# A feature-interaction tower: shifts dealt in pairs of chunks, weights loaded in another order, the first stores in two steps

**Profile.** The page is one execution under the profiler, slowest core; times in us unless marked ns, Lnnn a source line. Parts: engine busy times, 40 slices in busy tenths (PEclk is TensorE's granted clock), DMA queues, the critical chain, the costliest instruction groups (busy, mean ns, idle before and its releaser), DMA issues.

```text
span 660.1 us, 11975 instructions
## 1 busy us (share of the span) xinstructions
PE 625.4 (95%) x2825; PEld 494.2 (75%) x2825; DVE 531.9 (81%) x1198; ACT 500.6 (76%) x1601; POOL 491.0 (74%) x462
## 2 busy tenths in 40 slices
PE   0499799999999999999999999999999999999998
PEld 0167577777879777787879787887879787887767
DVE  1568868988884898989994898989994898989950
ACT  2257768988874798988884798988884798988951
POOL 6758898988888888988888888988888868350000
PEclk9999989999999999999999999999999999999999
DMA  6656440403113040403123040403123040000000
GB/s 213 151 154 215 127 129 4 130 4 79 56 32 104 10 125 3 131 3 97 37 46 89 9 126 3 129 5 89 45 43 91 7 125 2 0 1 0 1 0 1
DMA packets 57087, 43.20 MB, mean 65 GB/s; under 512 B 37269, under 2 KB 40202, under 8 KB 56901
## 3 DMA queue, kind: packets, MB, share of 16 engines
q1 hardware_dynamic: 51467, 40.54, 21.0%
q0 software_dynamic: 5120, 1.29, 2.6%
q10 hardware_dynamic: 442, 0.80, 0.4%
HBM read 40.67 MB, written 1.94 MB: 65 GB/s over the span
## 4 chain that ended last, share of the span: by engine, by line
PE 80%; POOL 12%; issue 4%; DMA 1%; ACTq 1%; DVE 0%; ACT 0%; SPq 0%; POOLq 0%
PE bank L540 19%; PE bank L542 18%; PE bank L541 18%; POOL emb L385 6%; PE g_ps L563 5%; PE g_ps L553 4%; POOL pairs L257 3%; PE x_ps L495 3%; PE x_ps L501 3%; PE x_ps L502 3%; PE x_ps L503 3%; POOL pair_low L424 2%; POOL pair_high L422 1%; PE turn_ps L480 1%; DMA emb<-in_tables,ids_all 1%
## 5 line engine op out<-in xcount | busy, mean ns | idle before, releaser
L698 ACT ACTIVATE terms<-bank,x_tokens 128x128 f32<-128x128 f32 x1472 | 459.6, 510 | 104.4 <-PE bank L542 94.6
L540 PE MATMUL bank<-w_high,x_high 128*128 128x512 f32 (+1 forms) x640 | 274.8, 429 | 1.1 <-DVE x_low L833 1.0
L870 DVE SCALAR_TENSOR_TENSOR chain<-bank,x_tokens,chain 128x128 f32<-128x128 f32 x768 | 218.8, 343 | 37.9 <-PE bank L542 36.5
L542 PE MATMUL bank<-w_high,x_low 128*128 128x512 f32 (+1 forms) x640 | 249.2, 389 | 0.0
L541 PE MATMUL bank<-w_low,x_high 128*128 128x512 f32 (+1 forms) x640 | 248.9, 389 | 0.0
L849 DVE TENSOR_REDUCE x<-terms 128x64 f32<-128x1600 f32 x128 | 231.5, 1809 | 0.4
L540 PEld LDWEIGHTS bank<-w_high,x_high 128*128 128x128 f32 x640 | 120.6, 188 | 35.4 <-issue 5.9
L541 PEld LDWEIGHTS bank<-w_low,x_high 128*128 128x128 f32 x640 | 120.8, 189 | 30.4 <-issue 4.1
L542 PEld LDWEIGHTS bank<-w_high,x_low 128*128 128x128 f32 x640 | 120.2, 188 | 26.0
L385 POOL DMA_INDIRECT emb<-in_tables,ids_block x120 | 115.3, 961 | 31.0 <-issue 27.8
L257 POOL TENSOR_TENSOR pairs<-pairs,firsts 117x512 f32<-117x512 f32 x90 | 116.9, 1300 | 6.3 <-DMA pairs<-x_scratch 5.4
(11 more groups left out here) (61 smaller groups left out, 340.1 us busy)
## 6 DMA issues: line engine op xcount, KB each, us to landing
pairs<-x_scratch SPq DMA_DIRECT2D x93, 234.0 KB
firsts<-x_scratch SPq DMA_DIRECT2D x16, 234.0 KB
w<-in_w SPq DMA_DIRECT2D x4, 624.0 KB, 8.6
fields_twice<-x_scratch SPq DMA_DIRECT2D x32, 78.0 KB
w<-in_w SPq DMA_DIRECT2D x1, 2496.0 KB, 11.3
pairs<-x_scratch SPq DMA_DIRECT2D x31, 78.0 KB
emb<-in_tables,ids_block POOLq DMA_INDIRECT x120, 2.4
x_scratch<-emb SPq DMA_DIRECT2D x16, 72.0 KB, 2.3
```

What stands on the lines that cost most here:

```text
L540: nc.tensor.matmul(ps, high, w1_high[:, ws], start=True, stop=False)
L542: nc.tensor.matmul(ps, low, w1_high[:, ws], start=False, stop=True).then_inc(s_y, 1)
L698: ins = nc.scalar.activation(terms[t % 2][:, :, ACT_FIELDS.index(i)], bank[k % RING][:, S * r:S * (r + 1)], ACT.Copy, scale=x0_tokens[t // ...
L870: ins = nc.vector.scalar_tensor_tensor(sums, block_ps, x0_i, b1_row[:, :] if step == 0 else v, ALU.mult, ALU.add)
```

**Timings so far.**

| what | value |
|---|---|
| median of three runs | 662.0 us (661.7 to 663.52) |
| the profiled execution, its span | 661.89 us, 660.1 us |
| PE busy | 625.4 us, 95% |
| DVE, ACT, POOL busy | 531.9, 500.6, 491.0 us |
| chain that ended last | PE 80%, POOL 12%, issue 4%, DMA 1% |
| PE busy from 0 to 32 us / 32 to 40 us / 40 to 50 us | 7.25 / 6.84 / 9.73 us |
| HBM traffic | 65 GB/s over the span |

**Computes.**

```python
e = stack([tbl_f[ids[:, f]] for f in range(39)], axis=1)      # 512 x 39 x 16
x0 = xk = e
for w, b in ((w0, b0), (w1, b1), (w2, b2)):
    xk = einsum('bid,bjd,ijs->bsd', x0, xk, w.reshape(39, fk, 128)) + b[None, :, None]
    outs.append(xk)
z = sum(concatenate(outs[1:], axis=1), axis=-1)               # 512 x 256
h = maximum(concatenate([z, dense_ctx], 1) @ W_top1 + b_top1, 0)
y = maximum(h @ W_top2 + b_top2, 0) @ W_top3
```

**Patch.** Shifts are dealt anew. Chunk c now holds the shifts c+1, c+7 and c+13 (before: 3c+1, 3c+2, 3c+3), so chunks 2p and 2p+1 read neighbouring rows of the scratch and one DMA loads both, 4 KB in a row. The weights `w0` keep their order in DRAM, go to their places by six DMAs in place of two, and are found through `weights_of`. The four loads of `w1` go out right behind the ids. The stores of a group are four in place of three: the first five gathers to both of their places, then the rest; in the first group the first two stores wait for the first five gathers only. GpSimd adds the table bases for the first group's ids alone before its first gather and the rest behind the first group's gathers. ScalarE splits `w1` first, and issues its share of the first loads after its copies of the context and of `w0`; VectorE forms the first group's products before `w0_low`, and its part of the `w1` split waits until the first group's gathers are written, not landed.

```diff
-STORE_DMAS = 3
-PART_OF_CHUNK = (0, 0, 1, 2, 3, 4, 5)
+STORE_DMAS = 4
+LOAD_CHUNKS = 2
+PART_OF_CHUNK = [c // LOAD_CHUNKS for c in range(CHUNKS)]
...
-        EARLY, LATE = 9, 5
+        EARLY, LATE = 13, 5
...
+        def weights_of(c):
+            return c if c == FULL_CHUNKS else 2 * (c % CHUNK_SHIFTS) + c // CHUNK_SHIFTS
...
-            for c in range(FULL_CHUNKS):
-                if mine[(c + 1) % 2]:
-                    eng.dma_start(pairs[g % 2][:, c, :], rotated(CHUNK_SHIFTS * c + 1, CHUNK_SHIFTS))\
-                        .then_inc(s_load[PART_OF_CHUNK[c]][g % 2], 16)
+            for part in range(PARTS - 1):
+                c = LOAD_CHUNKS * part
+                if mine[(part + 1) % 2]:
+                    eng.dma_start(pairs[g % 2][:, c:c + LOAD_CHUNKS, :],
+                                  bass.AP(x0.tensor, (c + 1) * GROUP, [[GROUP, FIELDS], [FULL_CHUNKS * GROUP, CHUNK_SHIFTS],
+                                                                       [1, LOAD_CHUNKS * GROUP]]))\
+                        .then_inc(s_load[part][g % 2], 16)
...
             sp.dma_start(field_base[:, :], a["field_base"]).then_inc(s_ids, 16)
+            for c in range(SPLITS):
+                cs = slice(SPLIT_COLS * c, SPLIT_COLS * (c + 1))
+                sp.dma_start(w2[:, cs], a["w1"][:, cs]).then_inc(s_w1[c], 16)
             sp.dma_start(ident[:, :], a["ident"]).then_inc(s_early, 16)
-            sp.dma_start(w0_pair[:, 0:FULL_CHUNKS, :], by_field(a["w0_pair"])).then_inc(s_early, 16)
+            for r in range(CHUNK_SHIFTS):
+                sp.dma_start(w0_pair[:, 2 * r:2 * r + 2, :], by_field(a["w0_pair"], r)).then_inc(s_early, 16)
...
-            def store_group(g):
+            def store_first(g):
+                for row in (0, FIELDS):
+                    dst = bass.AP(scratch[g % 2].tensor, row * GROUP, [[D, P], [GATHER_FIELDS * GROUP, WRAP_GATHERS], [1, D]])
...
+            def store_rest(g):
+                for first, count, k in ((WRAP_GATHERS, GATHERS - 1 - WRAP_GATHERS, P), (GATHERS - 1, 1, LAST_GATHER)):
...
+                if starting:
+                    sp.wait_ge(s_gather_first, 16 * WRAP_GATHERS)
+                    store_first(g)
...
+            add_base(slice(0, GATHERS))
             pool.wait_ge(s_ids_sum, 1)
...
             early_gathers(0, range(GATHERS))
+            add_base(slice(GATHERS, BLOCKS * GROUPS * GATHERS))
+            pool.wait_ge(s_ids_sum, 2)
+            pool.sem_inc(s_written, 1)
...
-            act.wait_ge(s_early, 16 * EARLY)
-            nc.scalar.mul(b2_sum[:, :], b2[:, :], float(D)).then_inc(s_b2, 1)
...
             for c in range(SPLITS):
                 split_w1(c)
-            act.wait_ge(s_store[0], 16 * STORE_DMAS)
-            load_group(act, 0, (False, True))
+            act.wait_ge(s_early, 16 * EARLY)
+            nc.scalar.mul(b2_sum[:, :], b2[:, :], float(D)).then_inc(s_b2, 1)
...
             nc.scalar.copy(w0_high[:, :, :], w0_pair[:, 0:FULL_CHUNKS, :]).then_inc(s_w0h, 1)
+            act.wait_ge(s_store[0], 16 * STORE_DMAS)
+            load_group(act, 0, (False, True))
             take_tokens(0, 0)
...
-                    dve.wait_ge(s_gather[0], 16 * GATHERS)
+                    dve.wait_ge(s_written, 1)
...
+            for c in range(CHUNKS):
+                products(nc.vector, 0, 0, c)
             dve.wait_ge(s_w0h, 1)
             nc.vector.tensor_tensor(w0_low[:, :, :], w0_pair[:, 0:FULL_CHUNKS, :], w0_high[:, :, :],
                                     ALU.subtract).then_inc(s_w0l, 1)
-            for c in range(CHUNKS):
-                products(nc.vector, 0, 0, c)
```

More of the change, by code:

```diff
@@ L65 @@
 SPLIT_COLS = FIELDS * S // SPLITS
-STORE_DMAS = 3
-PART_OF_CHUNK = (0, 0, 1, 2, 3, 4, 5)
+STORE_DMAS = 4
+LOAD_CHUNKS = 2
+PART_OF_CHUNK = [c // LOAD_CHUNKS for c in range(CHUNKS)]
 PARTS = PART_OF_CHUNK[-1] + 1
-LOAD_DMAS = [sum(1 + 2 * (c == 0) + 2 * (c == FULL_CHUNKS) for c in range(CHUNKS) if PART_OF_CHUNK[c] == part)
-             for part in range(PARTS)]
+LOAD_DMAS = [1 + 2 * (part == 0) + 2 * (part == PARTS - 1) for part in range(PARTS)]
 SPLIT_CHUNKS = (0, 1, 2, 3, 4, 5)
@@ L190, in dlrm_tower @@
         s_gather = [sem(f"gathered{n}") for n in range(2)]
+        s_gather_first = sem("first_groups_first_gathers")
+        s_written = sem("first_groups_gathers_written")
         s_store = [sem(f"x0_stored{n}") for n in range(2)]
@@ L261, in load_group @@
             x0 = scratch[g % 2]
-            def rotated(shift, count):
-                return bass.AP(x0.tensor, shift * GROUP, [[GROUP, FIELDS], [GROUP, count], [1, GROUP]])
             if mine[0]:
@@ L270, in load_group @@
                     .then_inc(s_load[0][g % 2], 16)
-            for c in range(FULL_CHUNKS):
-                if mine[(c + 1) % 2]:
-                    eng.dma_start(pairs[g % 2][:, c, :], rotated(CHUNK_SHIFTS * c + 1, CHUNK_SHIFTS))\
-                        .then_inc(s_load[PART_OF_CHUNK[c]][g % 2], 16)
-                if c == 0 and mine[0]:
+            for part in range(PARTS - 1):
[5 more added lines that the diff above has]
+                        .then_inc(s_load[part][g % 2], 16)
+                if part == 0 and mine[0]:
                     eng.dma_start(fields_twice[g % 2][0:FIELDS, :], x0[0:FIELDS, :]).then_inc(s_load[0][g % 2], 16)
@@ L279, in load_group @@
                 eng.dma_start(fields_twice[g % 2][FIELDS:LAST_ROWS, :], x0[0:FIELDS, :])\
-                    .then_inc(s_load[PART_OF_CHUNK[FULL_CHUNKS]][g % 2], 16)
+                    .then_inc(s_load[PARTS - 1][g % 2], 16)
             for r, shift in enumerate((SHIFTS - 1, 0)):
-                if mine[r]:
+                if mine[1]:
                     eng.dma_start(pairs[g % 2][FIELDS * r:FIELDS * (r + 1), FULL_CHUNKS, :],
                                   x0[shift:shift + FIELDS, :])\
-                        .then_inc(s_load[PART_OF_CHUNK[FULL_CHUNKS]][g % 2], 16)
+                        .then_inc(s_load[PARTS - 1][g % 2], 16)
         def blocks(eng, body):
@@ L295, in _, with by_field @@
         def _(sp):
-            def by_field(w):
-                return w.rearrange("(r i) c s -> i r (c s)", i=FIELDS)
+            def by_field(w, r):
+                return w[FIELDS * r:FIELDS * (r + 1), :, :].rearrange("i (q c) s -> (i q) (c s)", c=2)
             sp.dma_start(ids_all[:, :], a["ids"]).then_inc(s_ids, 16)
             sp.dma_start(field_base[:, :], a["field_base"]).then_inc(s_ids, 16)
+            for c in range(SPLITS):
+                cs = slice(SPLIT_COLS * c, SPLIT_COLS * (c + 1))
+                sp.dma_start(w2[:, cs], a["w1"][:, cs]).then_inc(s_w1[c], 16)
             sp.dma_start(ident[:, :], a["ident"]).then_inc(s_early, 16)
-            sp.dma_start(w0_pair[:, 0:FULL_CHUNKS, :], by_field(a["w0_pair"])).then_inc(s_early, 16)
-            sp.dma_start(w0_swap[:, 0:FULL_CHUNKS, :], by_field(a["w0_swap"])).then_inc(s_early, 16)
+            for r in range(CHUNK_SHIFTS):
+                sp.dma_start(w0_pair[:, 2 * r:2 * r + 2, :], by_field(a["w0_pair"], r)).then_inc(s_early, 16)
+            for r in range(CHUNK_SHIFTS):
+                sp.dma_start(w0_swap[:, 2 * r:2 * r + 2, :], by_field(a["w0_swap"], r)).then_inc(s_early, 16)
             sp.dma_start(w0_pair[0:LAST_ROWS, FULL_CHUNKS, :], a["w0_pair_last"]).then_inc(s_early, 16)
@@ L310, in _ @@
             sp.dma_start(b1_row[:, :], a["b1"].to_broadcast([P, S])).then_inc(s_early, 16)
-            for c in range(SPLITS):
-                cs = slice(SPLIT_COLS * c, SPLIT_COLS * (c + 1))
-                sp.dma_start(w2[:, cs], a["w1"][:, cs]).then_inc(s_w1[c], 16)
             sp.wait_ge(s_zero, 2)
@@ L321, in _ @@
                 sp.dma_start(ctx_t[rows, :], a["ctx_t"]).then_inc(s_ctx, 16)
-            def store_group(g):
-                for row, first, count, k in ((0, 0, GATHERS - 1, P), (0, GATHERS - 1, 1, LAST_GATHER),
-                                             (FIELDS, 0, WRAP_GATHERS, P)):
-                    dst = bass.AP(scratch[g % 2].tensor, (row + first * GATHER_FIELDS) * GROUP,
+            def store_first(g):
+                for row in (0, FIELDS):
+                    dst = bass.AP(scratch[g % 2].tensor, row * GROUP, [[D, P], [GATHER_FIELDS * GROUP, WRAP_GATHERS], [1, D]])
+                    src = emb[g % 2][:, 0:D * WRAP_GATHERS].rearrange("p (j d) -> p j d", d=D)
+                    sp.dma_start(dst, src).then_inc(s_store[g % 2], 16)
+            def store_rest(g):
+                for first, count, k in ((WRAP_GATHERS, GATHERS - 1 - WRAP_GATHERS, P), (GATHERS - 1, 1, LAST_GATHER)):
+                    dst = bass.AP(scratch[g % 2].tensor, first * GATHER_FIELDS * GROUP,
                                   [[D, k], [GATHER_FIELDS * GROUP, count], [1, D]])
@@ L334, in bring_group @@
                 turn = n * (GROUPS // 2) + (g // 2 + 1)
-                sp.wait_ge(s_gather[g % 2], turn * (16 * GATHERS))
+                starting = isinstance(n, int) and n * GROUPS + g == 0
```

(42 more changed lines are left out.)

**Estimate beforehand.** The prediction took the head as the bound, TensorE having nothing to do until 24.1 us. Gains of 1.5, 0.6, 0.3 and 1 us sum to 3.4 us, carried rigidly to 658.6 us, range 656.6 to 661.2 us.

**Effect.** New time over old: 1.0042, so close to no change.

| what | before | after |
|---|---|---|
| median of 20 runs each | 662.02 us (661.38 to 663.63) | 665.08 us (661.89 to 668.92) |
| ratio after to before | | 1.0042, 95% interval 1.0029 to 1.0054 |
| the profiled execution, its span | 661.89 us, 660.1 us | 667.2 us, 665.4 us |
| PE busy, and the rest of the span | 625.4 + 34.7 us | 629.3 + 36.1 us |
| first product of layer 1 starts | 40.27 us | 36.02 us |

What follows compares the result with a forecast made beforehand.

Steps and rivals of the forecast that it cites:

- A faster head: Start of the kernel through layer 0: gathers, last stores, id sum and layer 0's start were to gain 3.4 us together.
- an earlier landing of the gathers: Head, group 0: with w1 loaded before them, the last gathers should land about 1.5 us sooner.
- a shorter last store: Head, group 0: the last stores are two in place of three, some 0.6 us less.
- copies and products in a better order: Head: copies not behind load issues, products before w0_low; with shorter loads, layer 0 starts right behind warming, 1 us won.
- This gain is carried rigidly: From group 1 on: GpSimd moves as much as TensorE, so 3.4 us is kept; TensorE's later 6.4 us wait stays.
- no engine waits for a load behind the first group: The other fifteen groups: no engine waits for a load, so longer rows bring nothing there.
- The rival named: Head and stores: w0's 1 KB pieces delay early weights, VectorE's w1 part ends late, or products or fourth store cost more; 664 us, slower 0.07.
- 4 KB rows: Head: longer rows should shorten the loads, part of the 1 us won at layer 0's start.

**Why the prediction was wrong.**

The forecast was 658.6 us, a gain of 3.4 us; measured were 665.08 us, a loss of 3.1.

- **A faster head: right in the changed kernel's profile, but not a fixed gain.** The forecast had the head end 3.4 us sooner by an earlier landing of the gathers, a shorter last store and copies and products in a better order. Layer 1 starts at 36.02 us in place of 40.27, 4.25 us sooner. The terms came out otherwise: TensorE's warming products, the filler that runs ahead of layer 0, start 3.8 us sooner where the forecast had 2.4, and layer 0 behind them gives 0.5 us where it had 1. In the seven traces that keep the new order of the head, layer 1 starts at 35.78 to 37.62 us in five, and at 39.29 and 40.53 us in two.
- **"This gain is carried rigidly": the step that failed.** It held that GpSimd moves by as much as TensorE and not more, as it waited for TensorE at its first split (into a high and a low part) of group 1. That took GpSimd's own work up to there for unchanged. But VectorE's w1 subtractions, which now ran 2.8 us sooner, starved one of GpSimd's gathers: it was held up until they had all ended and took 6.24 us in place of 0.94. Group 1's loads were issued 4.0 us later, its products started 6.1 us later, and TensorE waited 7.1 us for them and then ran at a granted clock of 0.50 until about 60 us. These are the rows of one of the slower executions; four other traces with a starved gather and the new head show a wait of 3.0 to 4.4 us, a fifth none. VectorE's hold on that gather is the main cause: with the subtractions left out and all else of the change kept, no gather was starved and the kernel took 660.09 us, 1.9 us less than before. Left out, they give back about 5.0 us (ratio 0.9966 against 1.0042).
- **The carrying had little room even without that.** Before the change GpSimd waited only 0.73 us for TensorE at that split. Ahead of it stood its products of group 1, which had waited 5.42 us for that group's load, though the forecast says that no engine waits for a load behind the first group. So a split 3.4 us sooner needed these loads sooner too, and the forecast gave no reason for that. With the subtractions left out the products ended at 49.06 us; from that number, as an estimate, the split could come some 2 us before its old 51.18 us and not 3.4, however early TensorE was.
- **The rival named was another one.** The forecast feared that VectorE's w1 part would end late. It ended early, at 23.6 us in place of 26.4; its harm was to its neighbour. It also feared that the early weights would be held up. They were: VectorE had them at 15.75 us in place of 11.94. But w0's small pieces are not the reason, as with w0 in two loads it had them at 16.51 us. No run took the fourth store out alone.
- **The size of the gain, without the starved gather.** It is 1.9 us, not 3.4. In the profile of that run, with the subtractions left out, the warming products started 3.3 us sooner than before, but group 0's second load of two chunks kept VectorE until 31.28 us, TensorE waited 2.23 us in the middle of layer 0, its granted clock fell to 0.60, and layer 1 started 0.98 us sooner than before. There GpSimd's first split moved by the same 0.98 us, from 51.18 to 50.20 us, so the rigid carrying did hold for a gain of that size. The forecast had layer 0 start right behind the warming products and run through; the start was right, but it took the loads for quick enough. This loss does not hang on leaving the subtractions out: with them, and the whole id sum made first, TensorE waited 2.77 us for the same load and layer 1 started at 40.53 us.
- **4 KB rows: nothing.** The forecast gave them part of 1 us. Alone in the kernel before, the dealing took 661.88 us (ratio 1.0003), and taken out of the changed kernel it left 664.82 us (1.0049). The wait just told goes with it: TensorE waited inside layer 0, by 0.36 to 2.77 us, in six of the seven traces where one load brings two chunks, and in none of the four where each chunk has its own. That the pairs cause it was not tested by itself, and why that load comes later in some executions is open.

Still open is why GpSimd gets in between the subtractions in the kernel before and not in the changed one. Phase, how long before the end of a subtraction the gather starts, does not settle it: with VectorE half a microsecond later in the kernel before, the gather got in at the first boundary and the time stayed at 662.07 us. Nor is it the id sum ahead of the gathers: with the whole sum made first, a gather still took 5.94 us. With the eight small copies moved from ahead of the subtractions to behind them, the median fell to 660.89 us, but the one execution with a profile still had a gather of 5.38 us. In all six traces with a starved gather VectorE came to the subtractions straight from other work; in the four without one it had been idle for 7.2 to 8.0 us, but for one clearing in two of them. No run takes this apart, and none gave the changed kernel's subtractions their old, later release.

**What to carry to other kernels.**

Work on VectorE that moves to another time meets other work on GpSimd: before you move it, read which gathers run there, and what hangs on the last of them. A gain at the start of a chain is kept only if every feeder of the next stage keeps its time; follow each feeder, not only the engine that waits today. Where an engine waits today, the length of its wait is the room: 0.73 us of waiting cannot carry a gain of 3.4 us unless all that stands ahead of it moves too. A wait of 7 us cost TensorE more than 7 us here, since it started again at the lower clock, a granted 0.50 for another 7 us.

**What the runs showed of the hardware.**

- Four back-to-back VectorE subtractions of 128x1248 floats, 1.37 us apart and with both inputs in SBUF, can hold a GpSimd gather up to the end of all four: 6.24, 5.41, 5.48, 5.41, 5.94 and 5.38 us in six traces, each ending 0.8 to 0.9 us behind the last subtraction. In the kernel before, and in it with VectorE delayed or with the dealing alone, gathers got in at every boundary. The Trainium skill, "SBUF — State Buffer", section "SBUF: two separate sides", says that of a VectorE instruction with two SBUF inputs and a GpSimd instruction that reads SBUF, whichever starts first holds the shared port pair for the whole instruction. The traces of the kernel before agree, with 0.9 us from a boundary to the gather's end; those of the changed kernel differ, since the hold lasts over up to four instructions. The Trainium skill, same page, section "Who interferes with whom", infers that a `tensor_tensor` takes only the read side of the pair and that writing descriptors needs the write side. The 6.24 us show that a gather can be stalled beside it; whether by reading its row numbers from SBUF or by writing descriptors, no run shows.
- A GpSimd count placed behind one or two gathers was seen by VectorE at 18.05 and 18.04 us, before those gathers had ended at 18.70 and 24.40 us: here the count did not say that the gathers ahead of it were written.
